# Last layer's queries and keys in four slots of columns instead of three

**Profiler page.** The page is one execution under the profiler, slowest core; times in us unless marked ns, Lnnn a source line. Parts: engine busy times, 40 slices in busy tenths (PEclk is TensorE's granted clock), DMA queues, the critical chain, the costliest instruction groups (busy, mean ns, idle before and its releaser), DMA issues. The chain is left out here.

```text
span 1685.5 us, 58653 instructions
## 1 busy us (share of the span) xinstructions
PE 1570.7 (93%) x18950; PEld 1434.3 (85%) x18950; DVE 1274.9 (76%) x2781; ACT 1118.3 (66%) x3086; POOL 803.1 (48%) x1457
## 2 busy tenths in 40 slices
PE   4999999998379999999999999689999999999987
PEld 4888888886269999999999999578988988888973
DVE  5999999997875555555555555278999999999976
ACT  3999999996373333333334334278899999999951
POOL 5677777672013222222222322356677777777610
PEclk9999999999699999999999999779999999999976
DMA  3322222222117988888899889266666666666634
GB/s 94 106 72 71 71 72 71 72 74 55 54 41 206 261 255 258 256 256 260 253 258 256 253 259 247 77 211 206 220 232 235 238 226 231 235 239 226 218 99 150
DMA packets 217555, 302.35 MB, mean 179 GB/s; under 512 B 41597, under 2 KB 182610, under 8 KB 217490
## 3 DMA queue, kind: packets, MB, share of 16 engines
q1 hardware_dynamic: 200226, 263.01, 51.0%
q0 software_dynamic: 16032, 37.51, 8.2%
q10 hardware_dynamic: 1232, 1.00, 0.2%
HBM read 208.27 MB, written 93.15 MB: 179 GB/s over the span
## 5 line engine op out<-in xcount | busy, mean ns | idle before, releaser
L1089 ACT ACTIVATE prob<-ps_s,b1s 128x256 f32<-128x256 f32 x426 | 179.0, 472 | 345.0 <-PE ps_s L1056 306.7
L984 POOL DMA_INDIRECT xs<-zn_d,idx x71 | 68.8, 969 | 366.2 <-PE ps_t L1020 364.5
L1056 PE MATMUL ps_s<-xhi,w1hi_c 128*128 128x256 f32 x852 | 236.7, 296 | 1.6 <-ACT xhi L1082 1.6
L1056 PE MATMUL ps_s<-xhi,w1lo_c 128*128 128x256 f32 x852 | 226.9, 284 | 0.0
L1031 PE MATMUL ps_v<-probT,prob 128*128 128x192 f32 x852 | 208.3, 326 | 0.0
L1031 PE MATMUL ps_k<-probT,prob 128*128 128x192 f32 x852 | 208.1, 326 | 0.0
L417 PE MATMUL ps_q<-xT,wqk_c 128*128 128x128 f32 x1536 | 203.0, 284 | 3.0 <-ACT xT L659 2.2
L417 PEld LDWEIGHTS ps_q<-xT,wqk_c 128*128 128x128 f32 x1536 | 193.6, 199 | 7.2 <-issue 3.4
L640 ACT ACTIVATE kT<-ps_q,halves 128x128 f32<-128x128 f32 (+1 forms) x512 | 172.2, 364 | 3.3
L1056 PEld LDWEIGHTS ps_s<-xhi,w1hi_c 128*128 128x128 f32 x852 | 164.1, 193 | 2.0 <-ACT xhi L1082 2.0
L1056 PEld LDWEIGHTS ps_s<-xhi,w1lo_c 128*128 128x128 f32 x852 | 164.2, 193 | 0.0
(11 more groups left out here) (232 smaller groups left out, 4139.0 us busy)
## 6 DMA issues: line engine op xcount, KB each, us to landing
rel_d<-rpad SPq DMA_DIRECT2D x64, 864.0 KB
relb<-rel_d SPq DMA_DIRECT2D x64, 768.0 KB, 4.8
probT<-w2h SPq DMA_DIRECT2D x71, 576.0 KB
score<-w1h SPq DMA_DIRECT2D x71, 384.0 KB, 3.4
score<-w1h SPq DMA_DIRECT2D x142, 192.0 KB, 4.5
ys_d<-ys SPq DMA_DIRECT2D x71, 192.0 KB, 5.3
tok<-b2h SPq DMA_DIRECT2D x71, 96.0 KB
posb<-base_d SPq DMA_DIRECT2D x128, 48.0 KB, 2.7
```

The source lines that it names most:

```text
L1056: last = pe.matmul(dst, w, x, start=(k == 0), stop=(k == len(terms) - 1))
L1089: last = act.activation(hT[b][:, c, :], ps_s[:, j, (c % 2) * BLK:(c % 2) * BLK + BLK], ACT.Gelu, bias=b1s[b][:, c:c + 1])
```

**Starting point.**

| what | value |
|---|---|
| time, median of 3 runs | 1676.58 us (1675.99 to 1681.23) |
| the profiled execution: its own time, its span | 1687.72 us, 1685.5 us |
| last layer in its even part, in the span | about 1200 to 1600 us |
| TensorE matmul (PE) busy over the span | 1570.7 us, 93% |
| VectorE (DVE) busy | 1274.9 us, 76% |
| ScalarE (ACT) busy | 1118.3 us, 66% |
| query and key projection, L417, both layers | 1536 matmul records, 203.0 us |
| key copies, L640, both layers | 512 operations, 172.2 us |

**Task.**

```python
def _L1_attn_ref(x, qkv_w, qkv_b, out_w, out_b, rel_pos_emb):
    ...
    qkv = x @ qkv_w.T + qkv_b
    qkv = qkv.reshape(Bx, Tx, 3, NHEAD, HEAD_DIM)
    q = qkv[:, :, 0].transpose(0, 2, 1, 3)
    k = qkv[:, :, 1].transpose(0, 2, 1, 3)
    v = qkv[:, :, 2].transpose(0, 2, 1, 3)
    attn_scores = jnp.einsum('bhtd,bhsd->bhts', q, k)
    ...
    rel_scores = jnp.einsum('bhtd,tsd->bhts', q, rel_emb)
    attn = jax.nn.softmax((attn_scores + rel_scores) * scale, axis=-1)
    out = jnp.einsum('bhts,bhsd->bhtd', attn, v)
    ...
```

**Modification.** The last layer alone gets four slots: queries of two heads, queries of the third, keys of the third, keys of two heads, in all 512 columns, the whole of `ps_q`. The query slots lie side by side and both fill all 128 partitions, so one operation copies them; the third head's keys are copied by one operation and the other two as before. TensorE does eight matmuls for them instead of six. The weights, the row of relative embeddings added to them, and the buffer that carries that row are widened to match. Layer 0 keeps three slots.

```diff
-SLOTS = 3
+SLOTS = [3, 4]
...
-        qk_w = [weights("wqk0", SLOTS * 128), weights("wqk1", SLOTS * 128)]
+        qk_w = [weights(f"wqk{l}", SLOTS[l] * 128) for l in range(2)]
...
-        wo1t_s = sb("wo1t_s", [128, 512 + 128])
+        wo1t_s = sb("wo1t_s", [128, 512 + 256])
...
-                    for j in range(2 * SLOTS):
+                    for j in range(2 * SLOTS[l]):
                         slot, chunk = j // 2, j % 2
                         o = slot * 128
                         last = pe.matmul(ps_q[:, o:o + 128], qk_w[l][chunk][:, o:o + 128],
...
                 def queries():
                     if st.has("qk"):
                         q4 = st.four("qk")
                         act.wait_ge(S["qk_ps"], done("qk"))
+                        if l == 1:
+                            act.activation(qT[q4][:].rearrange("p s k -> p (s k)"), ps_q[:, 0:256], ACT.Copy)\
+                                .then_inc(S["q_sb"], 1)
+                            return
                         act.activation(qT[q4][:, 0], first, ACT.Copy)
                         act.activation(qT[q4][lo, 1], mixed[lo], ACT.Copy)
                         act.activation(qT[q4][hi, 1], mixed[lo], ACT.Copy).then_inc(S["q_sb"], 1)
 
                 def keys_out():
-                    if st.has("qk"):
+                    if st.has("qk") and l == 1:
+                        q4 = st.four("qk")
+                        act.activation(kT[q4][:, 2], ps_q[:, 256:384], ACT.Copy)
+                        for a in range(2):
+                            ins = act.activation(kT[q4][:, a], ps_q[:, 384:512], ACT.Identity, bias=0.0,
+                                                 scale=halves[:, a:a + 1])
+                        ins.then_inc(S["k_sb"], 1)
+                    elif st.has("qk"):
...
-def head_slots(wq, bq, wk, bk):
+def head_slots(wq, bq, wk, bk, slots):
...
     for g in range(G):
-        out[:, 1, g % 2, odd_half(g, 2)] = q[:, g, 2]
-        out[:, 1, 2 + g % 2, odd_half(g, 2)] = k[:, g, 2]
-    return full_chunks(out.reshape(D + 1, SLOTS * 128))
+        if slots == 3:
+            out[:, 1, g % 2, odd_half(g, 2)] = q[:, g, 2]
+            out[:, 1, 2 + g % 2, odd_half(g, 2)] = k[:, g, 2]
+        else:
+            out[:, 1, g, odd_half(g, 2)] = q[:, g, 2]
+            out[:, 2, g, odd_half(g, 2)] = k[:, g, 2]
+    return full_chunks(out.reshape(D + 1, slots * 128))
```

More of the change, by code:

```diff
@@ L266, in tower @@
         wot = [(w[:, 0:256], w[0:D1, 256:512]) for w in wot_s]
-        rel_row = wo1t_s[D1:D1 + 1, 256:256 + SLOTS * 128]
+        rel_row = wo1t_s[D1:D1 + 1, 256:256 + SLOTS[1] * 128]
         at_lane = [kT[p][:, 0, :] for p in range(4)]
@@ L622, in body @@
                 lo, hi = slice(0, 64), slice(64, 128)
-                first, mixed, third = [ps_q[:, 128 * i:128 * i + 128] for i in range(SLOTS)]
+                first, mixed, third = [ps_q[:, 128 * i:128 * i + 128] for i in range(3)]
                 def queries():
@@ L1677, in beside @@
     return out
-def head_slots(wq, bq, wk, bk):
-    out = np.zeros((D + 1, SLOTS, G, 2, DH), np.float32)
+def head_slots(wq, bq, wk, bk, slots):
+    out = np.zeros((D + 1, slots, G, 2, DH), np.float32)
     q, k = [rows(w, b).reshape(D + 1, G, A, DH) for w, b in ((wq, bq), (wk, bk))]
@@ L1686, in head_slots @@
         out[:, 0, :, a] = q[:, :, a]
-        out[:, 2, :, a] = k[:, :, a]
+        out[:, slots - 1, :, a] = k[:, :, a]
     for g in range(G):
-        out[:, 1, g % 2, odd_half(g, 2)] = q[:, g, 2]
-        out[:, 1, 2 + g % 2, odd_half(g, 2)] = k[:, g, 2]
-    return full_chunks(out.reshape(D + 1, SLOTS * 128))
+        if slots == 3:
[5 more added lines that the diff above has]
+    return full_chunks(out.reshape(D + 1, slots * 128))
 def laid_out(v):
@@ L1705, in laid_out @@
             rel32[g, half, :, half] = rel[REL - 1]
-    relrow = np.zeros((SLOTS, G, 2, DH), np.float32)
-    relrow[2] = rel[REL - 1]
+    relrow = np.zeros((SLOTS[1], G, 2, DH), np.float32)
+    relrow[3] = rel[REL - 1]
     for g in range(G):
-        relrow[1, 2 + g % 2, odd_half(g, 2)] = rel[REL - 1]
+        relrow[2, g, odd_half(g, 2)] = rel[REL - 1]
     return {
@@ L1714, in laid_out @@
         "gamma": a["L0_tok_gamma"].reshape(1, D), "beta": a["L0_tok_beta"].reshape(1, D),
-        "wqk0": head_slots(a["L0_attn_Wq"].T, a["L0_attn_bq"], a["L0_attn_Wk"].T, a["L0_attn_bk"]),
+        "wqk0": head_slots(a["L0_attn_Wq"].T, a["L0_attn_bq"], a["L0_attn_Wk"].T, a["L0_attn_bk"], SLOTS[0]),
         "wv0": full_chunks(beside(rows(a["L0_attn_Wv"].T, a["L0_attn_bv"]), a["L0_ffn_Wr"])),
@@ L1723, in laid_out @@
         "br": a["L0_ffn_br"].reshape(1, E),
-        "wqk1": head_slots(qkv[0:D].T, qb[0:D], qkv[D:2 * D].T, qb[D:2 * D]),
+        "wqk1": head_slots(qkv[0:D].T, qb[0:D], qkv[D:2 * D].T, qb[D:2 * D], SLOTS[1]),
         "wv1": full_chunks(beside(rows(qkv[2 * D:].T, qb[2 * D:]), a["L1_ffn_weights_in"].T)),
@@ L1728, in laid_out @@
         "relblk": relblk.reshape(128, A * G * REL), "rel32": rel32.reshape(128, 2),
-        "relrow": relrow.reshape(1, SLOTS * 128), "wout": a["L1_ffn_weights_out"],
+        "relrow": relrow.reshape(1, SLOTS[1] * 128), "wout": a["L1_ffn_weights_out"],
     }
```

**Forecast.** The prediction took TensorE to bound the last layer's even steps, with VectorE close behind. Matmuls adding 28.6 us, less 4 us of absorbed gather waits, gave 24.6 us more and a forecast of 1701 us, range 1690 to 1707 us.

**Effect.** The kernel now needs 0.9% more time.

| kernel | time, median (range, runs) | ratio to the kernel before |
|---|---|---|
| before | 1677.80 us (1672.81 to 1681.23, 6) | 1 |
| changed | 1689.65 us (1687.46 to 1698.69, 6) | 1.009 (95%: 1.0069 to 1.0111) |

The change costs 0.9%, 12 us by the medians and 15 us by the ratio (0.009 x 1677.8). Profiles are of single executions.

A forecast was written before the change was run, and what follows sets the result against it.

The forecast's parts named there:

- What bounds the even step: Last layer's 64 even steps, 7.90 us each: TensorE is the bound, VectorE a few hundredths of a us behind, ScalarE a third.
- The price of the two matmuls: TensorE's projection in each last-layer step: four more records at 0.112 us add 0.45 us, 28.6 us over 64 steps.
- What the longer step swallows: VectorE's gather waits, 0.12 us a step or 8 us in the last layer: half, 4 us, disappears in the longer step.
- the sum: Whole last layer: matmul price less the gather waits absorbed, 28.6 - 4 = 24.6 us added to the time.
- ScalarE's saving: Query and key copies in each last-layer step: fewer copies make ScalarE some 0.7 us a step shorter.
- None of it on the path: Last layer: the 0.7 us a step ScalarE saves doesn't shorten the time, since TensorE isn't seen waiting for these copies.
- The strongest way to the other side: Even steps: TensorE-ScalarE lock-step lets shorter copies pay; step about 7.9 us, time about 1675 us; within 0.3% had chance 0.05.

**Why the prediction was right in direction and 10 us too high.**

The main cause of the 0.9% is the two added matmuls. In the changed kernel the even step of the last layer is set by TensorE, and a step takes 8.36 us where it took 7.90; with the two matmuls alone added to the kernel before, and ScalarE's seven copies left as they were, the mean step was the same 8.39 us and the kernel took 1701.53 us against 1678.85 (ratio 1.0116, 1.0080 to 1.0152).

**What bounds the even step: TensorE, with VectorE a few hundredths behind and ScalarE third.** Right. With two matmuls taken away from the kernel before, which leaves out half of the contraction for two slots, the mean step fell by 0.03 us only, from 8.03 to 8.00, because TensorE then waited for VectorE, which was busy for 99.21 of 100 us. With two more than the changed kernel has it rose by 0.44 us, from 8.39 to 8.83. So in the even step the first added pair of matmuls cost 0.36 us, the second its full price of 0.44 and a removed pair gave almost nothing: the kernel before stood at the corner between the two bounds. TensorE's matmul busy share (99.25 of 100 us) alone didn't tell this. The Trainium skill (Perfetto Trace Analysis, Identifying the Most-Contended Engine) says that matmul busy time is a poor measure of TensorE's headroom and points to the share of peak arithmetic and to the busy time of the weight loads instead. Here the weight loads were busy for 89.7 of 100 us before and 91.1 after, which doesn't show the corner either; taking two matmuls away and adding two did.

**The price of the two matmuls: 0.112 us a record, 0.45 us a step, 28.6 us in 64 steps.** Right in the even step: sixteen records took 1.79 us, and the step in the timeline grew by 0.46 us. That all 64 tiles pay it wasn't shown: the mean steps are of fifty tiles, and the filling and the end are not even.

**What the longer step swallows: half of the 8 us for which VectorE waits for gathered rows, 4 us.** Right in kind, a little small. The mean step grew by 0.36 us where the matmuls cost 0.45, so 0.09 us a step or some 6 us in 64 were swallowed. With the two matmuls alone VectorE waited for the gather for 6.2 us in 300, longer than before, at no cost. With this the even steps come to 64 x 0.356 = 22.8 us, near the 24.6 us of the sum.

**ScalarE's saving: 0.7 us a step, none of it on the path that sets the end.** The size was put a little low: between 1200 and 1600 us ScalarE was busy for 95.4% at 8.03 us a step before, 7.66 us a step, and for 81.2% at 8.39 after, 6.81 us, so 0.85 us less. A part of it comes from a detail that is easily overlooked in the diff: the third head's key copy no longer takes its factor from a column of `halves`, and it took 0.28 us where the others take 0.38. From the changed kernel's groups between 1200 and 1600 us (busy, mean ns of one, idle before):

```profile
L642 ACT ACTIVATE kT<-ps_q,halves 128x128 f32<-128x128 f32 x94 | 30.0, 384 | 0.0
...
L640 ACT ACTIVATE kT<-ps_q 128x128 f32<-128x128 f32 x47 | 13.1, 280 | 0.0
```

The Trainium skill (ScalarE: Activation LUTs, What ACT_TABLE_LOAD costs) gives 186 ns plus 0.833 ns an element with immediate operands and some 93 ns more for an operand read from a column; for 128 elements that makes, as an estimate from these figures, 293 and 386 ns, and the trace agrees within 13 ns.

"None of it on the path" is the step that failed. It is right for the even steps beside eight matmuls, where the mean step was the same with seven copies as with four. It was taken over to the whole layer, and that is wrong for the kernel before at least: with four copies and the six matmuls kept, a kernel that leaves the third head's queries and keys unsorted, it took 1672.73 us against 1678.85 (ratio 0.9964, 0.9943 to 0.9986), a gain of 6 us. There a part lay in fewer waits for gathered rows (mean step 8.03 to 7.95).

The rest must lie where the pipeline isn't full, and there the traces point the same way. From the layer's first projection matmul to the 11th tile's exponentials the three traces with four copies and six or eight matmuls took 105.7 to 109.1 us, the three with seven copies 113.8 to 118.7; with two matmuls fewer and seven copies it was 107.7, so the copies aren't the only thing that counts there. From the 61st tile's exponentials to the end the two traces of the changed kernel took 72.5 and 73.7 us, the two with eight matmuls and seven copies 77.3 and 77.5; with six matmuls and four copies it was 77.3 as well, so at the end, too, the copies aren't the only thing that counts.

The sum can be set right as far as the times go. The two matmuls without the saved copies cost 17 to 20 us by the ratios (1.0101 and 1.0116, in two kernels), not 24.6: the even steps hold some 2 us less than the sum, and the rest of this difference was not traced. The whole change cost 15 us (1.009, 1.0069 to 1.0111), so the saved copies, which I had put at nothing, gave back some 2 to 4 us of it, with intervals that overlap. The matmuls' effect and the copies' effect, each measured alone on the kernel before, multiply to 1.0116 x 0.9964 = 1.0080, within the interval of the whole change. The measured 1689.65 us stands 0.35 us below the lower edge of the range I gave, 1690 to 1707 us.

How much the copies are worth beside eight matmuls stays open: with seven copies put back the changed kernel took 1698.65 us against 1695.04 on the same chip, and the intervals of the two overlap. That ScalarE's saving acts through the clock in the filling is supported by eight traces but wasn't isolated; no kernel here saved the copies in the first tiles only. What shortens the end was not tried either.

**The strongest way to the other side: that TensorE's steps are tied to ScalarE's copies, so that the shorter copies pay for the two matmuls.** It isn't so: with the copies alone shortened the mean step fell by 0.08 us only, from 8.03 to 7.95.

**What to carry to other kernels.**

Where two engines are full at once, the trade "a little more on one for less on a third" is paid nearly in full (here 0.36 of 0.45 us a step) and earns little more than what the third engine gave at the ends of the pipeline. Read the even step and the filling apart. In an even step the groups of all engines start at the same distance, so that distance doesn't say which engine sets it; a kernel with a little work taken from one engine and one with a little added to it do. What holds the filling is seen in who ends the waits of the first tiles. And compare stretches that repeat, not spans: here two profiled spans were equal while the medians were 12 us apart.

**What the runs showed of the hardware that was not expected.**

TensorE's granted clock while a pipeline fills differed with the work of another engine. At the start of the last layer TensorE had been waiting for its first input for 13.5 to 13.7 us (one wait, for the normalised rows), and the filling then begins at half speed, the lower level of 1.2 GHz: between 1084 and 1088 us the granted clock was 0.50 in all eight traces. Between 1100 and 1120 us it was granted 0.66 to 0.67 on the mean in all four traces with seven copies a tile and 0.83 to 0.96 in all four with four. The Trainium skill (TensorE: Matmul & The Clock Gate, What's actually happening) says that the throttled clock is the default and that activity releases it; the traces agree with the direction, as the kernels that come to 2.4 GHz sooner are those in which TensorE waits less for ScalarE (before its score matmuls, from 1084 to 1202 us, 4.3 to 4.6 us in the four traces with four copies, 5.4 to 6.2 us in the four with seven). That the shorter waits cause the earlier rise was not isolated. The clock can also fall back later in the filling. In the changed kernel's first trace two neighbouring stretches read

```profile
1120.00:1130.00 10.00, 8.96 (x161) 8.22 (x158) 8.74 (x12) 7.69 (x15) 6.12 (x8) 1.00 0.66 211
1130.00:1140.00 10.00, 10.00 (x99) 9.02 (x99) 7.66 (x12) 5.56 (x16) 4.95 (x7) 0.66 0.77 261
```

In the second one TensorE is busy all the time and gets through 99 records instead of 161, and that step took 10.89 us instead of 8.36. How many long steps the filling has differs from trace to trace: the kernel before had five above 9 us among its first ten, with a mean granted clock of 0.78 to 0.89 in them, the changed kernel two in one trace, at 0.86 and 0.81, and one in the other, at 1.00. So a fall of the clock goes with most of them but not with all, and how much of the scatter of the times comes from it is not shown.
